# Stages A and B of the next image at the joints of the stages, and the first image's y stored unsplit, in a spectral mixing kernel

**Profiler page.** The page is one execution under the profiler, slowest core; times in us unless marked ns, Lnnn a source line. Parts: engine busy times, 40 slices in busy tenths (PEclk is TensorE's granted clock), DMA queues, the critical chain, the costliest instruction groups (busy, mean ns, idle before and its releaser), DMA issues.

```text
span 745.8 us, 14214 instructions; the slowest of 8 cores (737.5 to 745.8 us)
## 1 busy us (share of the span) xinstructions
PE 688.3 (92%) x5624; PEld 625.0 (84%) x5624; DVE 487.8 (65%) x1129; ACT 443.2 (59%) x785; POOL 152.0 (20%) x134
## 2 busy tenths in 40 slices
PE   1798999998999899998999899998999899998984
PEld 0598888988999788887999788887999788887973
DVE  0486655574687666676787766676787666666755
ACT  2786666764344578875454578875454566665320
POOL 2002444320000244440000244440000154440000
PEclk9977888888899899999999999999999899999997
DMA  7972000001556750000666850000566300000567
GB/s 218 280 232 81 1 1 1 2 1 41 162 178 201 225 198 2 1 1 2 180 202 196 237 204 2 1 2 1 167 200 202 111 2 1 1 2 1 171 211 226
DMA packets 33576, 77.31 MB, mean 104 GB/s; under 512 B 4099, under 2 KB 4741, under 8 KB 33510
## 3 DMA queue, kind: packets, MB, share of 16 engines
q1 hardware_dynamic: 33506, 76.40, 33.9%
q10 hardware_dynamic: 4, 0.00, 0.0%
HBM read 51.22 MB, written 25.17 MB: 102 GB/s over the span
## 4 chain that ended last, share of the span: by engine, by line
PE 82%; DMA 8%; DVE 5%; ACT 3%; SPq 1%; issue 1%; DVEq 0%; ACTq 0%
PE banks L472 26%; PE banks L500 15%; PE banks L403 10%; PE banks L526 10%; DMA out<-ring 4%; PE banks L540 4%; PE banks L442 4%; PE banks L541 4%; PE banks L444 4%; PE banks L443 4%; DMA tile<-x 3%; DVE y L821 2%; DMA ring<-x 1%; DVE ring L925 1%; ACT y L599 1%
## 5 line engine op out<-in xcount | busy, mean ns | idle before, releaser
L380 POOL TENSOR_TENSOR rest<-room,high 96x512 fp32r<-96x512 f32 (+1 forms) x64 | 78.4, 1242 | 433.0 <-ACT high L666 321.2
L500 PE MATMUL banks<-w_t_high,room 128*128 128x192 f16 x520 | 116.7, 254 | 2.4 <-DVE z L911 2.4
L599 ACT ACTIVATE y<-banks 128x512 f16<-128x512 f32 (+2 forms) x112 | 65.0, 620 | 85.1 <-PE banks L403 84.5
L472 PE MATMUL banks<-high,w_high 97*128 97x512 f32 (+5 forms) x272 | 113.5, 418 | 0.0
L526 PE MATMUL banks<-gh,z 128*128 128x128 f32 x768 | 103.8, 281 | 5.9 <-DVE z L911 5.9
L472 PE MATMUL banks<-high,w_rest 97*128 97x512 f32 (+5 forms) x272 | 107.1, 395 | 0.0
L442 PE MATMUL banks<-fh_high,y 128*128 128x128 f16 (+1 forms) x512 | 99.9, 233 | 7.7 <-DVE y L821 7.7
L403 PEld LDWEIGHTS banks<-fx_scaled,tile 128*128 128x128 f32 x712 | 96.8, 203 | 12.1 <-DVE y L821 4.6
L403 PE MATMUL banks<-fx_scaled,tile 128*128 128x128 f32 x712 | 98.7, 289 | 7.2 <-DVE y L821 7.2
L526 PEld LDWEIGHTS banks<-gh,z 128*128 128x128 f32 x768 | 98.0, 197 | 8.0 <-issue 6.7
L899 DVE SCALAR_TENSOR_TENSOR room<-banks,room 128x512 f16<-128x512 f32 (+2 forms) x68 | 45.3, 666 | 86.6 <-ACT room L685 86.3
(11 more groups left out here) (126 smaller groups left out, 1323.5 us busy)
## 6 DMA issues: line engine op xcount, KB each, us to landing
tile<-x SPq DMA_DIRECT2D x32, 768.0 KB, 13.9
ring<-x SPq DMA_DIRECT2D x96, 256.0 KB, 3.9
out<-ring SPq DMA_DIRECT2D x96, 256.0 KB, 2.8
z<-w SPq DMA_DIRECT2D x1, 194.0 KB
z<-w SPq DMA_DIRECT2D x1, 192.0 KB
gw<-g_w SPq DMA_DIRECT2D x1, 128.0 KB, 17.7
mir<-mirror SPq DMA_DIRECT2D x1, 128.0 KB, 15.7
fx<-f_x SPq DMA_DIRECT2D x1, 64.0 KB, 10.9
```

The source lines that it names most:

```text
L380: nc.gpsimd.tensor_tensor(rest[k % 2][0:C, part, 0:m * P], xs[k % 2][:, part, 0:m, :].rearrange("c k m -> c (k m)"), high[k % 2][0:C, part ...
L472: last = nc.tensor.matmul(o[:, 0:m * P], w, v, start=q == 0, stop=q == len(terms) - 1)
L500: last = nc.tensor.matmul(o[:, i], v[:, modes], w[:].rearrange("p (r c) -> p r c", r=2), start=q == 0, stop=q == len(terms) - 1)
```

**Starting point.**

| What | us |
|---|---|
| Time, median of 3 (lowest, highest) | 745.38 (745.37, 766.44) |
| The profiled execution: its own time | 747.64 |
| Its slowest core (core 1): span | 745.8 |
| Spans of all cores | 737.5 to 745.8 |
| TensorE waits for the weights' magnitudes at the start (one wait) | 16.2 |
| TensorE waits for y's rest ahead of stage B (4 waits) | 7.7 |
| TensorE waits for the last minimum of D ahead of stage E (4 waits) | 5.9 |

**Task.**

```
X   = rfft2(x, axes=(H, W))                       # 128 x 65 modes
o1r = relu(Xr@w1[0] - Xi@w1[1] + b1[0])           # per head, 96 x 96
o1i = relu(Xi@w1[0] + Xr@w1[1] + b1[1])
o2r = o1r@w2[0] - o1i@w2[1] + b2[0]
o2i = o1i@w2[0] + o1r@w2[1] + b2[1]
out = irfft2(softshrink(o2r, 0.01) + 1j*softshrink(o2i, 0.01)) + x
```

**Change tried.** For images 1 to 3, stage A starts inside B, C and D of the image before: its groups 0 to 3 in the last three steps of the chunk pipeline, groups 4 and 5 behind it, and the rest with E and F, six groups ahead of E where it was three behind. B of the next image's first three chunks goes among the last groups of E, with the first two splits of its result. PSUM banks are dealt anew: A takes the four of B, E those of C, and F two in place of three; u has two tiles in place of four and no longer shares room with other tiles. For image 0, stage A runs wholly on the unscaled table, y is stored as fp32 by a plain copy (two thirds on ScalarE, a third on VectorE), and B is one fp32 product with the scaled table for each slot. The first two of eight loads of x go ahead of the weights, and the other tables and the ring come after all of x.

```diff
     PIECES = [(sum(sizes[:i]), m) for sizes in [[GC] * (GROUPS - 3) + [3, 1, 2, 2, 2, 1, 1]] for i, m in enumerate(sizes)]
     NP = len(PIECES)
-    FIRST_BANKS = 7
-    E_BANKS, F_BANKS, A_BANKS, U_TILES = 2, 3, 3, 4
-    F_BEHIND, A_BEHIND = 2, 3
+    FIRST_VECTOR = [g for g in range(6, NP) if g % 3 == 2]
+    WEIGHT_PIECES, SUM_PIECES = 6, 20
+    E_BANKS, F_BANKS, A_BANKS, U_TILES = 2, 2, 4, 2
+    F_BEHIND = 2
...
-    SUM_STEPS = [0, 1, 2, 3, 4, 5, 5, 6, 7, 7, 8, 9, 9, 10, 11, 12]
+    SUM_STEPS = [0, 1, 2, 2, 3, 4, 4, 5, 6, 6, 7, 8, 8, 9, 10, 10]
     assert len(SUM_STEPS) == SUMS
     assert CL % GC == 0
 
@@ -78,8 +79,13 @@
 
 
     G_STEP = 2
+    A_STEPS = {NCH - 3: [0], NCH - 2: [1], NCH - 1: [2, 3]}
+    A_LAST = [4, 5]
+    A_LEAD = sum(map(len, A_STEPS.values())) + len(A_LAST)
+    B_SLOTS = {GROUPS - 4: 0, GROUPS - 3: 1, GROUPS - 1: 2}
+    HEAD_SLOTS = {GROUPS - 3: -3, GROUPS - 2: -2}
...
-    SUMMED = 13
+    SUMMED = 11
...
-        room = sb("room", [P, 4 * CK * P])
+        first_x = sb("first_x", [P, 2 * CK * P])
+        operands = sb("operands", [P, 4, CK * P], F16)
+        us = sb("us", [P, U_TILES, GC, H])
...
+        e_bank = c_bank
+        f_bank = d_bank
         assert BANKS_OF[SUMMED][0][0] % 2 == 0
         l1_sums = d_bank[0][:, 2 * DK * C:2 * DK * C + SUMS]
         w1_sums, b1_sums = c_bank[1][:, 0:2 * P], c_bank[0][:, 0:2 * P]
         w2_sums, b2_sums = d_bank[0][:, 0:2 * C], d_bank[1][:, 0:2 * C]
...
+        def first_ready(g):
+
+            if g in FIRST_VECTOR:
+                return first_y_vector, FIRST_VECTOR.index(g) + 1
+            return first_y, g + 1 - sum(v < g for v in FIRST_VECTOR)
 
         def a_banks(n):
 
 
-            return c_bank + b_bank[3:4] if n else c_bank + b_bank + d_bank[1:2]
+            return b_bank[2:4] + b_bank[0:2] if n else b_bank
...
+        def first_slots(g):
+
+            c0, m = PIECES[g]
+            return y[:, :, c0:c0 + m]
...
+            sp.dma_start(fx[:], f_x).then_inc(fx_in, 16)
+            load_x(0, 0, 2)
             sp.dma_start(w1_raw, w1).then_inc(w_in, 16)
             sp.dma_start(w2_raw, w2).then_inc(w_in, 16)
-            sp.dma_start(fx[:], f_x).then_inc(fx_in, 16)
-            load_x(0)
+            load_x(0, 2, LOADS)
+            sp.dma_start(fh[:], f_h).then_inc(fh_in, 16)
+            sp.wait_ge(x_loaded[LOADS - 1], 16)
             for dst, src in ((gw[:], g_w), (fh_high[:], f_h_high), (fh_rest[:], f_h_rest),
                              (fh_low[:], f_h_low), (gh[:], g_h), (mir[:], mirror)):
                 sp.dma_start(dst, src).then_inc(tables_in, 16)
...
+                if n and g < A_BANKS:
+
+                    pe.wait_ge(combined, n * NCH if g >= 2 else n * NCH - 1)
+                if n and g == 0:
+
+                    pe.wait_ge(fx_ready, n + 1)
                 if g >= len(a_banks(n)):
 
-                    pe.wait_ge(y_ready, n * NP + g - len(a_banks(n)) + 1)
+                    if n:
+                        pe.wait_ge(y_ready, (n - 1) * NP + g - len(a_banks(n)) + 1)
+                    else:
+                        pe.wait_ge(*first_ready(g - len(a_banks(n))))
                 if c0 % CL == 0:
 
                     pe.wait_ge(x_loaded[c0 // CL], 16 * (n + 1))
-                table = fx if first_pieces(n, g) else fx_scaled
+                table = fx_scaled if n else fx
...
+            def first_transform(n, group):
+
+                if n < IMAGES:
+                    for g in pieces_of(group):
+                        stage_a(n, g)
+
             def stage_b(n, k):
                 if k == 0:
 
-                    pe.wait_ge(y_ready, (n + 1) * NP)
+                    if n:
+                        pe.wait_ge(y_ready, n * NP)
+                    else:
+                        pe.wait_ge(first_y, NP - len(FIRST_VECTOR))
+                        pe.wait_ge(first_y_vector, len(FIRST_VECTOR))
...
+                        if n == 0:
+                            last = nc.tensor.matmul(o[0:C, i * P:(i + 1) * P], y[:, slot, :], fh_scaled[:], start=True,
+                                                    stop=True)
+                            continue
                         o = o[0:rows, i * P:(i + 1) * P]
                         nc.tensor.matmul(o, hi, fh_high[:], start=True, stop=False)
                         nc.tensor.matmul(o, hi, fh_rest[:], start=False, stop=False)
...
-                if k >= NCH - 2:
-
-                    pe.wait_ge(combined, n * NCH + k + 1)
-                elif k:
+                if k:
 
                     pe.wait_ge(o_ready, n * NCH + k)
+                elif n:
+
+                    pe.wait_ge(u_ready, n * GROUPS)
                 m = len(CHUNKS[k])
                 hi, lo = high[k % 2], rest[k % 2]
-                for t, o in enumerate(o_banks(k)):
+                for t, o in enumerate(c_bank):
...
-            weight_sums()
-
             pe.wait_ge(fx_in, 16)
-            pe.wait_ge(w_bounds, 1)
-            for g in range(FIRST_BANKS):
+            for g in range(NP):
+                if g == WEIGHT_PIECES:
+                    weight_sums()
+                if g == SUM_PIECES:
+                    channel_sums(0)
                 stage_a(0, g)
-            channel_sums(0)
             for n in range(IMAGES):
                 if n == 0:
 
                     pe.wait_ge(fx_ready, 1)
-                if n == 0:
-                    for g in range(FIRST_BANKS, NP):
-                        stage_a(n, g)
-                if n == 0:
-
                     pe.wait_ge(w1_ready, 1)
                     pe.wait_ge(w2_ready, 1)
                     pe.wait_ge(tables_in, 16 * TABLES)
...
                 for k in range(-3, NCH):
-                    if k + 3 < NCH:
+                    if k + 3 < NCH and (k >= 0 or n == 0):
                         stage_b(n, k + 3)
+                    for group in A_STEPS.get(k, []):
+                        first_transform(n + 1, group)
                     if k == 1:
                         merge_real(n)
                     if 0 <= k + 1 < NCH:
                         stage_c(n, k + 1)
                     if k >= 0:
                         stage_d(n, k)
-                if n + 1 < IMAGES:
-
-                    pe.wait_ge(fx_ready, n + 2)
+                for group in A_LAST:
+                    first_transform(n + 1, group)
                 for s in range(GROUPS + F_BEHIND):
                     if s < GROUPS:
                         stage_e(n, s)
-                    if s == GROUPS and n + 1 < IMAGES:
-                        for g in pieces_of(GROUPS - A_BEHIND):
-                            stage_a(n + 1, g)
                     if s >= F_BEHIND:
                         stage_f(n, s - F_BEHIND)
-                    if A_BEHIND <= s < GROUPS and n + 1 < IMAGES:
-                        for g in pieces_of(s - A_BEHIND):
-                            stage_a(n + 1, g)
-                if n + 1 < IMAGES:
-                    for q in range(GROUPS - A_BEHIND + 1, GROUPS):
-                        for g in pieces_of(q):
-                            stage_a(n + 1, g)
+                    first_transform(n + 1, A_LEAD + s)
+                    if s in B_SLOTS and n + 1 < IMAGES:
+                        stage_b(n + 1, B_SLOTS[s])
...
             def split_y(n, g):
 
                 act.wait_ge(a_done, n * NP + g + 1)
-                if first_pieces(n, g):
-
-                    act.wait_ge(y_scaled, g + 1)
                 nc.scalar.activation(y_slots(g, 0), a_piece(n, g), ACT.Copy, scale=1 / SPLIT).then_inc(y_high, 1)
 
-            def scale_y(g):
+            def copy_y(g):
 
                 act.wait_ge(a_done, g + 1)
-                act.wait_ge(scale_ready, 1)
-                nc.scalar.activation(a_piece(0, g), a_piece(0, g), ACT.Copy, scale=y_scale[0]).then_inc(y_scaled, 1)
+                nc.scalar.activation(first_slots(g), a_piece(0, g), ACT.Copy).then_inc(first_y, 1)
...
```

More of the change, by code:

```diff
@@ L110, in fourier_mixer_kernel @@
         z = sb("z", [P, C * P])
-        room = sb("room", [P, 4 * CK * P])
+        first_x = sb("first_x", [P, 2 * CK * P])
+        operands = sb("operands", [P, 4, CK * P], F16)
+        us = sb("us", [P, U_TILES, GC, H])
         high = [sb(f"high{i}", [P, 2, CK * P], F32R) for i in range(2)]
         rest = [sb(f"rest{i}", [P, 2, CK * P], F32R) for i in range(2)]
-        operands = room[:, 2 * CK * P:].bitcast(F16).rearrange("p (i k) -> p i k", k=CK * P)
         t1_high, t1_rest = [operands[:, i, :] for i in (0, 1)], [operands[:, i, :] for i in (2, 3)]
-        us = [room[:, i * CK * P:(i + 1) * CK * P].rearrange("p (c h) -> p c h", c=GC) for i in range(4)]
+        us = [us[:, i] for i in range(U_TILES)]
         real_z = sb("real_z", [P, 2, 2, C])
@@ L123, in fourier_mixer_kernel @@
         t2_high = [t2_high[:, i, :] for i in range(2)]
-        xs = [t[0:C].rearrange("c (r k m) -> c r k m", r=2, m=P) for t in (room[:, 0:2 * CK * P], second_x[:])]
```

(130 more changed lines are left out.)

12 lines of the change are left out of this document (3 added, 9 removed).

**After the run.** Faster: a run takes 4.0% less time than it did.

| | us |
|---|---|
| Before, median (lowest to highest) | 745.38 (745.27 to 766.44) |
| Changed, median (lowest to highest) | 715.95 (715.05 to 732.54) |
| Ratio, 95% interval | 0.960 (0.958 to 0.962) |

The kernel became 29.4 us faster. The predicted time was 711, the range 698 to 726. The profiled execution is the one of 732.54 us, in which two of the eight cores (4 and 5) had a lower clock in the first image; so stages are read from core 1, which did not.

A forecast was written before the change was run, and what follows sets the result against it. TensorE was taken to bound the kernel, busy 688.3 of 745.8 us. Gains of 14 (head), 17 (between images) and 7 (before E) made 38 us, less 4 for the clock: about 711 us, range 698 to 726.

The forecast's parts named there:

- the head: Before the first C: B starts at about 36 us, 22 us gained, less 8 to 9 us for fp32 B; net about 14.
- the joints: Between images: less TensorE idling and a fuller clock, 17 us over three; before stage E, another 7 us.
- those from D to E: Before stage E: TensorE's idle wait for ReLU and minimum filled with A's matmuls, 7 us gained over three.
- the clock: Image 0: TensorE's 0.81 clock may last its time rather than its work, so 4 us taken off the gain.
- A runs as x lands: Image 0, stage A: unscaled tables let it run during loading, only plain copies follow, B at about 36 us.
- The fp32 B: Image 0, stage B: 0.27 us per slot replaces three fp16 matmuls; over 127 slots gives back 8 to 9 us.
- The way to no gain that was named: Later images: fuller TensorE draws 0.81 for 120 us more, costing 23 us, about 734 us; within 2% had chance 0.12.

**Why the prediction's range held and its terms did not.**

Stages A and B transform an image, C and D are its two complex layers, E and F transform it back. The prediction was a sum: 14 us in the head (all that comes before the first C), 17 at the joints from one image's F to the next one's C, 7 at those from D to E, less 4 for the clock, which gives 711 us. The kernel took 715.95. The total is near, but no term is, and that is luck: the head gave 2 to 3 us, the joints 8 to 12, and the clock, booked as a loss of 4, gave some 21.

**The clock, the main cause.** The prediction took 4 us off because TensorE's clock of 0.81 in the first image might last its time. It did not take into account that the stretch might not come: that is the step that failed most. (That it lasts its time is borne out: 161 us on the two cores of the changed kernel that had it, with other work in it, against 161 to 165 before.) Before, all eight cores ran from about 45 to 209 us at 0.81; in the changed kernel's executions near 716 us every core had a mean of 0.974 to 0.988 over the whole run, where it was 0.933 to 0.947 before. In one execution of the changed kernel, C and D of the first image took 121.0 us on a core at 0.81 and 104.0 on one at full clock (2.4 GHz). With the new head alone, on a chip where the old kind of head fell to 0.81 on every core, six of eight cores had none in image 0: C and D took 101.2 us against 116.9, and E and F 61.7 against 67.0, together 21.0 us. With the joints alone the 0.81 stayed and the kernel took 740.2 us. In three traces of kernels with the old kind of head, the one before included, all 24 cores had the long stretch in image 0; in three with the new kind, 6 of 24 had it. So some 21 us came from the clock by way of the head, of 35.4 by which the core that was slowest before fell, or 32.7 in the mean of the cores; the kernel's time, that of its slowest core, fell by 29.4. The new head does not make it certain: in one of four executions of the changed kernel two cores had the 0.81 in the first image, and it took 732.5 us, 13 under before. With it on every core the time would be 732 to 737 us (an estimate: that execution, or 716 and 21), under 2% gained.

What in the head does it is only partly known. With y unsplit and the rest of the head as before the clock fell at 48 us all the same and stayed down to 210, so it is neither the split nor the three fp16 products. With the ring's transfers held back until A was done it fell at 47 us too, but on a chip where it was back before the first C, so for the long stretch the transfers are not ruled out. What is left is when stage A runs, with the order of loads that goes with it: before, an unbroken run of 17 us after the loading; now, spread over the loading, with a stall and half clock in between. That this is the cause was argued and not shown. An unbroken run of 17 us is not needed: on the two cores of the changed kernel that fell, the clock did so at 15.7 us, after 7 us of A, and with the new head alone two cores fell at 39.7 us, after the stall. A run with the weights' sums later in the head stood elsewhere instead, on a chip where the clock followed another pattern. The Trainium skill, page "TensorE: Matmul & The Clock Gate", section "Seeing it yourself", tells of a current limiter that takes a whole die to 13/16 of the clock once three of its cores run dense matmuls, and holds it there while the load lasts. The level agrees, 0.8125 in the clock's records. The rest does not agree here: cores of one die differed (0.949 and 0.942 beside 0.980 and 0.986), and before, TensorE came back to 1.0 at 209 us in the middle of E and F, the same stage on either side.

**The head.** Expected was B at 36 us, 22 us earlier; it started at 51.1, and C at 55.0 in place of 63.0, 8 us earlier. The failed step is "A runs as x lands". The first two loads were used up by 15.8 us; the third was not there before 21.6 (seen as a wait for x in the run with the weights' sums later). In their order behind it then stood the weights' six sums at half clock to 27.9 us, and 18 of 24 groups' worth of A came after that, the first of them at half clock as well. The fp32 B was priced at 8 to 9 us and cost 5.9 at 0.81 and 4.6 at full clock (101.2 us for C and D with it, 96.6 in images without it), within C and D. The head without its effect on the clock is thus 2 to 3 us, and not 14.

**The joints.** Expected were 24 us. The gaps between the last F and the next C went as expected, 32.2 us over three on core 1, less the work moved elsewhere. But with the joints alone only 12 us were left on that core from the first C on, and 8 in the mean of the cores. TensorE's wait ahead of E fell as well, from 5.9 to 1.5 us. The failed step is that the sum put nothing against these gains for a load that the gap had hidden. What took the other half: x of image 2 is loaded once the last group of image 0 is stored; with no gap left, the chunks of image 1 begin at that moment, and ScalarE's first sum of that x still stood in step 0, as before, where it waited next to nothing then (1.3 us in two waits for x in the whole kernel). Now ScalarE stood 7.1 us, stage D stood behind it (6.7 us in two waits), and the clock dropped to 1.2 GHz for nearly 7 us. With the sums started in step 2 in place of step 0, C and D took 99.9 us in place of 106.5 and 103.6, and the cores without 0.81 in image 0 took 695.9 to 698.6 us in place of 700.7 to 714.1. That adds 10 us to the 8 to 12: most of the 24 were there, and one list, left nearly as it was, kept the 10 away. E and F took 62.4 us in place of 61.7 in each of the first three images at full clock; that stretch now holds other work (482 matmuls recorded in place of 463), and no run separates what the two banks of F have in it.

**The way to no gain that was named**, more 0.81 in later images, did not come on the chip of the result. It came on the other two. The traces of the variants there show it as E and F of 72 us in place of 62, and the kernel before was slow there as well (787.8 and 754.3 us), though no trace of it was taken.

**What to carry to other kernels.**

Read the granted clock by stage first, and treat a stretch at a lower clock as something that the change may add or remove: here it was worth some 21 us, more than the head's and the joints' own 10 to 15. When a gap between stages is closed, look for what used the gap silently, such as a load that was hidden in it; an in-order engine that waits for that load holds up everything behind it. And price "starts as the data lands" by when each load lands under all cores' traffic, not by when the last one does.

**What the runs showed of the hardware.**

- Three chips gave three patterns of 0.81 for kernels with the old kind of head: from 45 to 209 us only; the same and again for about 160 us in later images on some cores; and, on the third, for 9 to 13 us in stage A and then in each E and F (0.83 there, 71 to 73 us in place of 62).
- On the first two chips every stretch of 0.81 that the end of the kernel did not cut short lasted 159 to 165 us, wherever it began (from 15.7 to 554 us) and whatever stages stood in it; shorter drops to half clock inside it did not end it.
- Cores fell to 0.81 in pairs (0 and 1, 2 and 3, 4 and 5, 6 and 7), each within 0.3 us in every trace. With the new head one pair fell in image 0 (4 and 5 in the changed kernel, 6 and 7 with the head alone and with the later sums), while the other pair of its die stayed at 1.0.
- A wait of a few us of TensorE came with about 7 us at half clock: on core 1 the wait of 3.9 us so cost about 3.4 us more.
